# Second attention over two passes: VectorE's small work spread over the slots of a batch, and a normalization's root placed ahead of the scatter on GpSimd

### What does this kernel compute?

```python
x = _layernorm(x + _L0_ffn_ref(x, ...), axis=-1)      # its end: "front" of a batch
x = _layernorm(x + _L1_attn_ref(x, ...), axis=-1)     # "tail" of a batch

def _L1_attn_ref(x, Wqkv, Wout, Wpos, coeffs):
    ...
    logits = jnp.einsum('bihd,bjhd->bhij', q, k) * scale + pos_bias[None]
    attn = jax.nn.softmax(logits, axis=-1)
    out = jnp.einsum('bhij,bjhd->bihd', attn, v).reshape(B, S, D)
    return jnp.einsum('bsd,ed->bse', out, Wout)

def _L1_ffn_ref(hidden_states, gate_w, ...):
    ...
    logits = x @ gate_w.T
    top_id = jnp.argmax(logits, axis=-1)
    score = jax.nn.sigmoid(jnp.max(logits, axis=-1))
    xs = x * score[:, None]
    ...
```

### What was edited?

The front and the tail get statistics buffers of their own, so that the two normalizations may overlap in time. VectorE's small work is cut into smaller pieces that lie at more slots: the front's product and sum move from slots 17 and 18 to 8 and 9, its statistics from 18 to 13, 16 and 17, and its scaling from slot 25 to 26 and 27; the tail's statistics, scaling, routing and slot count are divided in the same way. TensorE's and ScalarE's small steps from slot 14 on move by one to two slots to match. On GpSimd the root for the front comes ahead of the scatter. No operation is added or taken away, apart from how they are grouped. The buffers, the prologue, the epilogue and the pieces that only mirror those shown are cut.

```diff
@@ -1323,9 +1327,13 @@
                             in_offset=bass.IndirectOffsetOnAxis(ap=rows[:, t:t + 1], axis=0)
                         ).then_inc(sem("y_in"), 16)
 
-                def power(n):
-                    pool.wait_ge(sem("var_ready"), n)
+                def tail_power(s):
+                    pool.wait_ge(sem("var_ready"), s.b + 1)
                     nc.gpsimd.tensor_tensor(rstd[:], ve[:], keep.minus_half[:], ALU.pow).then_inc(sem("rstd_ready"), 1)
+
+                def front_power(s):
+                    pool.wait_ge(sem("front_var_ready"), s.b + 1)
+                    nc.gpsimd.tensor_tensor(front_rstd[:], front_ve[:], keep.minus_half[:], ALU.pow).then_inc(sem("front_rstd_ready"), 1)
 
                 def scatter(s):
                     pool.wait_ge(sem("slot_ready"), s.b + 1)
@@ -1355,23 +1363,25 @@
                     if on.front:
                         gather(s.ahead().ahead())
                     if on.tail:
-                        power(2 * s.b + 2 if on.nxt else 2 * NB - 1)
+                        tail_power(s.back())
+                    if on.front:
+                        front_power(s.ahead().ahead())
+                    if on.tail:
                         scatter(s.back())
                     if on.front:
-                        power(2 * s.b + 3)
                         split(s.ahead().ahead(), pool, nc.gpsimd, ops)
 
                 ops = Own(pool, sem("pool_own"))
                 gather(at(0))
                 for k in range(2):
@@ -1506,28 +1516,28 @@
                     if p == 12:
                         pe.wait_ge(sem("m_ready"), group_of(s, 3))
                         out_turn(s, 0)
-                    if on.tail and p == 14:
+                    if on.tail and p == 16:
                         pe.wait_ge(sem("on_read"), GROUPS * b + 1)
                         route_turn(s.back())
-                    if on.tail and p == 15:
+                    if on.tail and p == 17:
                         route_logits(s.back())
-                    if p == 18:
+                    if p == 19:
                         pe.wait_ge(sem("on_read"), GROUPS * b + 1)
                         if on.tail:
                             pe.wait_ge(sem("lg_read"), b)
                         tops_turn(s, 3)
-                    if p == 20:
+                    if p == 21:
                         pe.wait_ge(sem("m_ready"), group_of(s, 4))
                         out_turn(s, 1)
-                    if on.tail and p == 22:
+                    if on.tail and p == 23:
                         pe.wait_ge(sem("on_read"), GROUPS * b + 2)
                         route_count(s.back())
-                    if on.nxt and p == 25:
+                    if on.nxt and p == 26:
                         pe.wait_ge(sem("on_read"), GROUPS * b + 2)
                         if on.tail:
                             pe.wait_ge(sem("count_read"), b)
                         tops_turn(s.ahead(), 0)
-                    if p == 27:
+                    if p == 28:
                         if on.nxt:
                             pe.wait_ge(sem("m_ready"), group_of(s, 5))
                         else:
@@ -1653,13 +1663,13 @@
                         tail_turn(s.back())
                     if p == 11:
                         tops_high(s, 2)
-                    if on.tail and p == 15:
+                    if on.tail and p == 17:
                         route_turn(s.back())
-                    if on.tail and p == 18:
+                    if p == 20:
+                        tops_high(s, 3)
+                    if on.tail and p == 21:
                         route_exp(s.back())
-                    if p == 19:
-                        tops_high(s, 3)
-                    if on.nxt and p == 26:
+                    if on.nxt and p == 27:
                         tops_high(s.ahead(), 0)
                     if on.front and p == 30:
                         front_turn(s.ahead().ahead())
@@ -1707,14 +1717,39 @@
                     own.did(v.tensor_tensor(yb[:], yb[:], keep.prob[:, bass.ds(T * s.b, T)].unsqueeze(2)
                                             .to_broadcast([P, T, W]), ALU.mult))
 
-                def front_stats(s):
+                def front_add(s):
                     own.wait()
                     own.did(v.tensor_tensor(yb[:], yb[:], x1[:], ALU.add))
+
+                def stats(src, st, some):
+                    for t in some:
+                        own.did(v.bn_stats(st[:, t, :], src[:, t, :]))
+
+                def spread(st, mv, ve, ready):
+                    own.wait(alone=True)
+                    for t in range(T):
+                        own.did(v.bn_aggr(mv[:, t, :], st[:, t, :]))
                     own.wait()
-                    norm_stats(v, own, yb, st, mv, ve, sem("var_ready"))
-
-                def front_apply(s, n):
-                    norm_apply(v, yb, x2[s.par], mv, sem("rstd_ready"), rstd, n, sem("x2_ready"))
+                    v.tensor_scalar(ve[:], mv[:, :, 1], EPS, None, ALU.add).then_inc(ready, 1)
+
+                def scaled(src, dst, mv, rstd, some):
+                    for t in some:
+                        ins = v.tensor_scalar(dst[:, t, :], src[:, t, :], mv[:, t, 0:1], rstd[:, t:t + 1], ALU.subtract, ALU.mult)
+                    return ins
+
+                def front_stats(s, some):
+                    own.wait()
+                    stats(yb, front_st, some)
+
+                def front_spread(s):
+                    spread(front_st, front_mv, front_ve, sem("front_var_ready"))
+
+                def front_first(s):
+                    dve.wait_ge(sem("front_rstd_ready"), s.b + 1)
+                    scaled(yb, x2[s.par], front_mv, front_rstd, (0, 1))
+
+                def front_last(s):
+                    scaled(yb, x2[s.par], front_mv, front_rstd, (2, 3)).then_inc(sem("x2_ready"), 1)
 
                 def tops(s, n):
 
...
+                def route_tops(s):
                     dve.wait_ge(sem("rl_ps"), s.b + 1)
                     v.tensor_copy(lg[:], rl_ps).then_inc(sem("lg_read"), 1)
                     dve.wait_ge(sem("lg_read"), s.b + 1)
-                    route(v, own, keep, lg, top, idx, idxf, oh)
+                    apart(dve, sem("dve_passed"))
+                    for t in range(T):
+                        own.did(v.max(top[:, t, :], lg[:, t, :]))
+
+                def route_index(s):
+                    own.wait(alone=True)
+                    for t in range(T):
+                        own.did(v.max_index(idx[:, t, :], top[:, t, :], lg[:, t, :]))
+                    own.wait()
+                    own.did(v.tensor_copy(idxf[:], idx[:, :, 0]))
+
+                def route_onehot(s):
+                    own.wait()
                     v.tensor_tensor(oh[:], keep.iota[:].unsqueeze(1).to_broadcast([P, T, E]),
                                     idxf[:].unsqueeze(2).to_broadcast([P, T, E]), ALU.is_equal).then_inc(sem("oh_ready"), 1)
 
...
+                def route_runs(s):
+                    dve.wait_ge(sem("count_ready"), s.b + 1)
+                    own.did(v.tensor_copy(runs[:, 0, :], keep.run[:]))
+                    own.wait()
+                    for t in range(T):
+                        nxt = runs[:, t + 1, :] if t < T - 1 else keep.run[:]
+                        own.did(v.tensor_tensor(nxt, total_ps[:, t, :], runs[:, t, :], ALU.add))
+                        own.wait()
+
                 def route_slots(s):
-                    dve.wait_ge(sem("count_ready"), s.b + 1)
+                    own.did(v.tensor_tensor(sel[:], before_ps, runs[:], ALU.add))
+                    own.wait()
                     dve.wait_ge(sem("oh_ready"), s.b + 1)
-                    slots_of(v, own, keep, runs, keep.run, oh, before_ps, total_ps, sel, slotf)
+                    apart(dve, sem("dve_passed"))
+                    own.did(v.tensor_tensor(sel[:], sel[:], oh[:], ALU.mult))
+                    own.wait()
+                    own.did(v.tensor_reduce(slotf[:], sel[:], AX, ALU.add))
+                    own.wait()
                     v.tensor_copy(keep.slots[:, bass.ds(T * s.b, T)], slotf[:]).then_inc(sem("count_read"), 1)
                     v.tensor_copy(slot[:], slotf[:]).then_inc(sem("slot_ready"), 1)
+
...
+                def early(s, p, on):
+
+                    if on.tail and p == 10:
+                        tail_sum(s.back())
+                    if on.tail and p == 18:
+                        route_tops(s.back())
+                    if p == 29:
+                        out_norm(s, 2)
 
                 def others(s, p, on):
                     if p == 3:
                         tops_low(s, 1)
                     if on.tail and p == 7:
                         out_norm(s.back(), GROUPS - 1)
+                    if on.front and p == 8:
+                        front_sum(s.ahead().ahead())
+                    if on.front and p == 9:
+                        front_add(s.ahead().ahead())
```

(120 more changed lines are left out.)

### Where does the old version spend its time?

How to read it: one execution, slowest core, us unless ns; L and a number is a source line. 1 busy time by engine, 2 the same in 40 slices (tenths; PEclk the granted TensorE clock), 3 DMA queues, 4 the chain that set the end, 5 groups by cost and what they waited for, 6 DMA issues and landing times. The chain is left out here.

```text
span 2474.5 us, 49255 instructions
## 1 busy us (share of the span) xinstructions
PE 2020.6 (82%) x15436; PEld 1044.8 (42%) x15436; DVE 1505.0 (61%) x4598; ACT 1078.0 (44%) x2723; POOL 799.2 (32%) x811
## 2 busy tenths in 40 slices
PE   8488788877594498998898898889888989859885
PEld 5255565556371133333333333333333333336553
DVE  6278878786214367666756666676567657333266
ACT  3355556553240154544444445445444545413221
POOL 4457878886003011121112112201221120000166
PEclk9689999998795599999999999999999999979999
DMA  2331101100462711111111111111111111044332
GB/s 75 105 137 35 35 30 34 34 30 31 153 210 85 130 45 57 56 57 44 57 57 54 39 54 60 46 49 56 57 44 57 56 47 40 15 145 163 123 94 85
DMA packets 111049, 171.90 MB, mean 69 GB/s; under 512 B 31894, under 2 KB 59670, under 8 KB 110822
## 3 DMA queue, kind: packets, MB, share of 16 engines
q1 hardware_dynamic: 101480, 150.20, 19.3%
q0 software_dynamic: 8192, 16.79, 2.3%
q10 hardware_dynamic: 1152, 2.10, 0.2%
HBM read 117.34 MB, written 59.04 MB: 71 GB/s over the span
## 5 line engine op out<-in xcount | busy, mean ns | idle before, releaser
L1729 DVE CUSTOM_DVE_ANT_0 c_sums<-c_s,bias 128x512 f32<-128x512 f32 x1024 | 664.6, 686 | 365.9 <-PE c_s L1387 301.2
L1599 ACT ACTIVATE c_pT<-c_u 128x512 f32<-128x512 f32 x1024 | 574.6, 596 | 702.1 <-PE c_u L1405 702.1
L1387 PE MATMUL c_s<-c_kst,c_qst 126*128 126x512 bf16 x1024 | 336.7, 398 | 128.1 <-DVE c_tops L1729 78.8
L1405 PE MATMUL c_u<-c_line,c_pick 128*32 128x512 bf16 x4096 | 322.5, 392 | 0.0
L1419 PE MATMUL c_o<-c_pT,c_vst 128*32 128x256 f32 x4096 | 316.8, 387 | 0.6 <-ACT c_pT L1599 0.5
L1397 PE MATMUL c_u<-c_qst,c_kst 128*128 128x512 bf16 x1024 | 313.4, 387 | 0.9 <-DMA c_qst<-tops_d 0.7
L1334 POOL DMA_INDIRECT zs_d<-c_xs,c_slot x64 | 63.1, 986 | 486.0 <-DVE c_slot L1791 469.5
L1387 PEld LDWEIGHTS c_s<-c_kst,c_qst 126*128 126x128 bf16 x1024 | 88.1, 102 | 285.9 <-DVE c_tops L1729 165.6
L505 ACT ACTIVATE v<-a_bank,gain 128x64 f32<-128x64 f32 x768 | 166.5, 344 | 57.1 <-DVE vp L718 57.1
L1419 PEld LDWEIGHTS c_o<-c_pT,c_vst 128*32 128x32 f32 x4096 | 124.9, 112 | 110.8 <-issue 8.7
L371 PE MATMUL a_bank<-wv,xT 128*128 128x512 f32 x256 | 154.7, 692 | 18.5 <-ACT v L505 13.4
(11 more groups left out here) (263 smaller groups left out, 2869.6 us busy)
## 6 DMA issues: line engine op xcount, KB each, us to landing
c_kst<-parts_d SPq DMA_DIRECT2D x192, 96.0 KB
c_qst<-parts_d SPq DMA_DIRECT2D x192, 96.0 KB
parts_d<-c_parts SPq DMA_DIRECT2D x32, 384.0 KB, 3.3
d_w<-in_wd SPq DMA_DIRECT2D x24, 384.0 KB, 3.0
b_w<-in_wb SPq DMA_DIRECT2D x24, 321.0 KB, 3.2
bias_d<-line_d SPq DMA_DIRECT2D x16, 448.0 KB
bias<-bias_d SPq DMA_DIRECT2D x1, 7168.0 KB, 21.9
c_line<-lparts_d SPq DMA_DIRECT2D x4, 1568.0 KB, 21.2
```

The lines of the kernel that those rows point to most:

```text
L1387: nc.tensor.matmul(s_ps[bank_of(n)][:], qst[0:ROWS_MAX, h, t * P:(t + 1) * P], kst[0:ROWS_MAX, h, :], start=True, stop=True).then_inc(sem( ...
L1405: mm = nc.tensor.matmul(u_ps[bank_of(n)][ARRAY * k:ARRAY * (k + 1), :].rearrange("k (t q) -> k t q", t=T), pick[:], line[:, G * j + i, T - ...
L1599: nc.scalar.activation(pT[n // G % 2][:, n % G, :], u_ps[bank_of(n)][:], ACT.Exp).then_inc(sem("exp_done"), 1)
L1729: v.tensor_tensor_reduce(sums[n % 2][:], s_ps[bank_of(n)][:], bias, 1.0, -3.0e38, ALU.add, ALU.max, top_s[j % 2][:, k:k + 1]).then_inc(sem ...
```

### What were the times without the change?

| | |
|---|---|
| time, median of 3 runs | 2460.97 us (2459.34 to 2465.8) |
| the profiled execution | 2476.27 us, its span 2474.5 us |
| busy in the span: TensorE, VectorE, ScalarE, GpSimd | 2020.6 (82%), 1505.0 (61%), 1078.0 (44%), 799.2 us (32%) |
| stretch 1540 to 1700 us, two batches: TensorE, VectorE, ScalarE, GpSimd busy | 141.25, 103.08, 76.98, 33.18 us of 160 us |
| granted TensorE clock in that stretch | 0.97 |

### Did it help?

New time over old: 0.9551, so faster.

The changed kernel takes 2350.82 us (median of 4 runs, 2344.85 to 2359.53) against 2461.67 us: a ratio of 0.9551, 95% interval 0.9515 to 0.9587, or 110.85 us less. The forecast was 2377 us with a range from 2364 us; the gain is larger than forecast.

What follows compares the result with a forecast made beforehand. TensorE bounds the stage, delayed by VectorE only where its lag uses up the three score banks. 5.9 + 1.4 - 0.5 = 6.8 us a batch, 13 batches, about 88 us, less a little, gives 2377 us, range 2364 to 2408 us.

Steps and rivals of the forecast that it cites:

- The long wait: At slot 25 VectorE idles for GpSimd's root behind the scatter; TensorE's resulting 3.58 us wait a batch should go.
- The slow stretch behind it: TensorE runs slowly after the long wait, 2.46 against 1.50 us to slot end; 1.4 us a batch should go.
- The short waits: TensorE's other 2.3 us a batch, from unsplit statistics and smaller pieces; about 0.5 us left around slots 25 to 27.
- The deduction: A little taken off the gain of about 88 us for new short waits; some 4 us.

### Why the gain was larger than forecast

**The main cause is the order on GpSimd.** Before the change, GpSimd issued the four indirect transfers of the scatter, 1.28 us each, before the root that VectorE needed for the entering batch. VectorE stood idle for 3.9 us in each of 13 batches (5.9 us in the last), the three banks of score tiles stayed full, and TensorE waited 3.6 us (5.6 us in the last) and then ran at the lower of its two clock levels for another 3 to 5 us. With that order changed alone, the root ahead of the scatter, the time fell by 3.03% (ratio 0.9697), some 75 us of the 110.85 us. The rest, 1.5%, comes from the other part of the change, and only on top of the order: with that part alone, the root behind the scatter again, the ratio was 0.994. That part (smaller pieces, moved slots, buffers of their own) was not taken apart further.

**The long wait** was forecast as 3.58 us in 13 batches, 46.5 us. Right: with the order alone TensorE's waits for the row maxima fell from 78.8 to 29.6 us, 49.2 us.

**The slow stretch behind it** was forecast as 1.4 us a batch, 18 us in all. That a stretch at the lower clock follows the wait and goes with it was right; the size was too small. With the order alone the busy time of TensorE's groups fell by 27.8 us with the same instructions: score matmuls 336.7 to 329.3, bias 322.5 to 317.7, values 316.8 to 310.9, the output turns 46.6 to 42.0, and the transposed scores by 5 ns each, 1024 times. The estimate was read at one wait and stopped at the end of the output turn, though the score matmuls after it still took 0.80 us, not 0.60. The clock fell behind every one of the 13 waits and stayed down until 2.8 to 4.6 us behind the wait's end, in two batches until about 5 us. Some 3 us of the 27.8 us are no clock but the lost overlap told of below (15 waits fewer). That leaves about 25 us for the clock, 1.9 us a batch.

The Trainium skill's page "TensorE: Matmul & The Clock Gate", section "HAM oscillation — how this bites in real kernels", describes such a kernel: a wait for data that comes back with each tile throws the array back to the lower clock each time. This case's traces agree, though here the wait is for VectorE and not for a transfer: in the batch shown above the granted clock was 0.57, as a mean, over the 4 us that begin with the end of a wait of 3.58 us, and it fell behind each of the 13 such waits.

What decides whether the clock falls stays open. With half of the scatter left ahead of the root it stayed at 1.00 behind waits of about 1 us and also behind one of 3.06 us, yet in the same run it fell behind a wait of 2.96 us at the end of a loop pass.

**The short waits** were forecast at 2.3 us a batch, of which 0.5 us was to stay: 23 us gained. Here the second part of the miss lies. From the order alone to the whole change the waits fell by 25.5 us (29.6 to 4.1), more than the forecast, because almost none stayed: 2.5 us over 1100 us, none over 0.3 us. And a wait costs more than its idle time. Two score matmuls in a row take 0.60 us, one alone 0.39 us; a wait between them takes that overlap away, about 0.2 us. So a wait of 1.04 us, seen with half of the scatter left ahead of the root, set the second matmul 1.43 us behind the first, where two without a wait are 0.22 us apart: 1.21 us lost. In the rows this shows as busy time: the score matmuls' went from 329.3 to 320.9 us while bias and values stayed (317.7 and 317.7, 310.9 and 311.3). The lengths of the single score matmuls, added up, hardly changed (401.4 and 400.2 us), but they ran in 535 unbroken stretches instead of 576: 41 breaks fewer, at about 0.2 us each, are the 8.4 us. With them the spreading is worth 33.9 us by the rows; the two ratios, 0.9697 and 0.9551, give 1.46% or 36 us, with intervals of some 0.4 points on either side of each ratio.

**The deduction** of some 4 us for new waits was not needed: no transfer came late.

So by the rows: 49.2 + 27.8 + 25.5 + 8.4 = 110.9 us, against 110.85 us measured. That the two agree to a tenth is luck. The rows come from one execution of each kernel, and those of before and after differ by 121.8 us in their spans. The stage itself, from its first to its last score matmul, took 1324.9 us before, 1247.0 us with the order alone and 1212.0 us after the change, 112.9 us less in all, so the rows do account for the stage; 8.3 us of the rest lie ahead of it, where nothing was changed.

The forecast had 46.5 + 18 + 23, less 4, and fell 26 us short. The step that failed is the price of a wait, its idle time plus a slow stretch read at one place. The overlap of the matmuls that a wait parts was put at nothing and was worth about 11 us (8.4 us, and 3 us of the 27.8 us). The slow stretch was put at 18 us and was worth about 25 us. The waits were to fall by some 70 us and fell by 74.7 us, and the 4 us taken off for new waits were not needed.

Why spreading alone gives so little: it leaves one slot instead of two between the slot count and the scaling. With the scatter still ahead of the root, VectorE's wait grew from 3.9 to 5.2 us a batch and TensorE's to 4.89 us. The short waits went, but the sum fell only from 78.8 to 68.7 us.

### What carries over to other kernels?

On an engine that works in program order, put what another engine waits for ahead of what is wanted only much later, such as the issue of a scatter: this swap of two lines was worth 3% here. Price a wait of TensorE by three things, its idle time, the overlap of the matmuls that it parts, and the clock behind it, and read the last over several of the waits. Judge a spreading of work only once the long wait is out: here it looked worth 0.6% while the long wait stood, and 1.5% on top of the order.

### What did the runs show of the hardware?

An indirect transfer of 128 rows occupied GpSimd for 1.28 us from issue to issue, more than its root of 128 x 4 elements (1.04 us). Four in a row held it for 4.9 us, where a slot of TensorE took 2.3 us after the change (74 us for a batch of 32 slots). Four further waits of TensorE, 13.6 us in all and up to 4.0 us, each with a slow stretch behind it, stand after the change as before (13.5 us). They lie some 154 us, one pass (two batches) of the loop over batches, apart, and the profile names nothing that they wait for; what they are was not tried.
